# Turning tiles on VectorE and ScalarE instead of TensorE in a layer-normalised graph network

**Trace summary.** How to read it: one execution, slowest core, us unless ns; L and a number is a source line. 1 busy time by engine, 2 the same in 40 slices (tenths; PEclk the granted TensorE clock), 3 DMA queues, 4 the chain that set the end, 5 groups by cost and what they waited for, 6 DMA issues and landing times.

```text
span 1439.6 us, 16425 instructions
## 1 busy us (share of the span) xinstructions
PE 1408.5 (98%) x6884; PEld 477.5 (33%) x6884; DVE 520.5 (36%) x928; ACT 102.9 (7%) x251; POOL 0.2 (0%) x4
## 2 busy tenths in 40 slices
PE   5899999999999999999999999999999999999998
PEld 1233333333333333333333333333333333333332
DVE  6211222221312222233577633431422405010888
ACT  1000000000000000000032111110110101010133
POOL 0000000000000000000000000000000000000000
PEclk9999999999999999999999999999999999999999
DMA  9999999999999999999799999999999999978994
GB/s 391 421 421 421 420 421 421 421 421 380 422 384 355 420 394 362 374 378 347 296 386 422 421 422 420 407 362 397 381 357 422 356 415 366 417 284 302 412 421 160
DMA packets 78553, 554.25 MB, mean 385 GB/s; under 512 B 8720, under 2 KB 10896, under 8 KB 11408
## 3 DMA queue, kind: packets, MB, share of 16 engines
q1 hardware_dynamic: 78480, 553.20, 95.6%
HBM read 551.07 MB, written 2.10 MB: 384 GB/s over the span
## 4 chain that ended last, share of the span: by engine, by line
PE 94%; DMA 5%; DVE 0%; SPq 0%; issue 0%; DVEq 0%
PE acc L708 54%; PE acc L713 35%; DMA raw<-in_blocks 5%; PE ps L761 1%; PE ps L755 1%; PE ps L757 1%; PE ps L735 1%; PE ps L723 1%; PE ps L767 0%; SPq L388 0%; DVE zh L626 0%; SPq L379 0%; DVE n L609 0%; DVE n L632 0%; DVE h_new L637 0%
## 5 line engine op out<-in xcount | busy, mean ns | idle before, releaser
L708 PE MATMUL acc<-raw,y 128*64 128x512 f32 x3584 | 780.9, 593 | 1.9 <-DMA raw<-in_blocks 1.9
L713 PE MATMUL acc<-raw,y 128*64 128x512 f32 x2560 | 572.3, 596 | 22.1 <-DMA raw<-in_blocks 22.1
L708 PEld LDWEIGHTS acc<-raw,y 128*64 128x64 f32 x3584 | 255.2, 137 | 501.4 <-issue 497.3
L713 PEld LDWEIGHTS acc<-raw,y 128*64 128x64 f32 x2560 | 178.6, 137 | 380.4 <-issue 340.9
L539 DVE TENSOR_TENSOR part<-acc,part 64x512 f32<-64x512 f32 x186 | 127.5, 685 | 247.1 <-PE acc L713 227.8
L540 DVE COPY part<-acc 64x512 f32<-64x512 f32 x19 | 13.0, 684 | 335.0 <-PE acc L708 330.3
L548 DVE TENSOR_TENSOR part<-acc,part 64x512 f32<-64x512 f32 x178 | 123.1, 692 | 6.2
L557 DVE TENSOR_TENSOR part<-acc,part 128x512 f32<-128x512 f32 x91 | 63.0, 692 | 171.1 <-PE acc L708 171.1
L415 ACT ACTIVATE st<-st 128x4 f32<-128x4 f32 x16 | 3.3, 205 | 695.8 <-DVE st L593 695.8
L423 ACT COPY mt<-ps 64x256 f32<-64x256 f32 x32 | 11.8, 368 | 380.4 <-PE ps L735 377.3
L430 ACT ACTIVATE r<-ps,bias 128x256 f32<-128x256 f32 x32 | 15.2, 474 | 148.1 <-PE ps L757 148.1
(11 more groups left out here) (63 smaller groups left out, 270.7 us busy)
## 6 DMA issues: line engine op xcount, KB each, us to landing
raw<-in_blocks SPq DMA_DIRECT2D x523, 1024.0 KB, 10.8
out_x<-x1w SPq DMA_DIRECT2D x16, 128.0 KB, 9.3
x1w<-in_x SPq DMA_DIRECT2D x1, 1024.0 KB, 7.7
x1w<-in_x SPq DMA_DIRECT2D x1, 512.0 KB, 5.6
x1w<-in_x SPq DMA_DIRECT2D x1, 384.0 KB, 3.4
mt<-in_staged SPq DMA_DIRECT2D x1, 262.0 KB, 21.4
consts<-in_consts SPq DMA_DIRECT2D x1, 256.0 KB, 23.6
x1w<-in_x SPq DMA_DIRECT2D x1, 160.0 KB, 2.3
```

The costliest lines, as they stand in the source:

```text
L708: last = nc.tensor.matmul(bank[side, :], (y13, y2)[half][:, u["k"], kt, :], moving, start=opens and kt == 0, stop=closes and kt == KT - 1)
L713: last = nc.tensor.matmul(bank[side, :], (y13, y2)[half][:, u["k"], kt, :], moving, start=opens and kt < 2, stop=closes and kt >= KT - 2)
```

**Old kernel.**

| | before |
|---|---|
| median of 3 runs | 1441.18 us (1439.96 to 1441.92) |
| the profiled execution's own time | 1441.33 us |
| its span in the profile | 1439.6 us |
| PE busy | 1408.5 us (98%) |
| DVE busy | 520.5 us (36%) |
| ACT busy | 102.9 us (7%) |
| DMA, mean | 385 GB/s, queue busy 95.6% |
| adjacency blocks loaded | 523 |
| chain that ended last | PE 94%, DMA 5% |

**Task.**

```python
def ggc(x, adj, W, wih, whh, bih, bhh):            # a gated graph layer, 64 channels
    m = adj @ (x @ W)
    i_r, i_z, i_n = split(m @ wih.T + bih, 3)
    h_r, h_z, h_n = split(x @ whh.T + bhh, 3)
    r, z = sigmoid(i_r + h_r), sigmoid(i_z + h_z)
    n = tanh(i_n + r * h_n)
    return (1 - z) * n + z * x

h = relu(layernorm(x))                             # product 1 multiplies this
x = x + (adj @ h) @ weight
h = relu(layernorm(x))                             # y2: product 2, state of the first gated layer
h3 = relu(ggc(h, adj, W1, ...))                    # y3: product 3, state of the second
return x + relu(ggc(h3, adj, W2, ...))
```

**Modification.**

`turn` leaves TensorE. VectorE transposes y2 by squares of 32 x 32 into a new tile `yt` and ScalarE puts the squares in their places with eight copies. The residual is transposed in the same way (`lay`, `laid`, sixteen copies) once the row's y2 is made; the last row's is held back 30 us in the plan. The new state goes back through TensorE for the first four rows of the middle part only; for the other twelve VectorE transposes it (`unturn`) and ScalarE spreads the squares with a ReLU in sixteen instructions (`spread`). The plan lets the gates start when both the sum and the turned state are there. Its rule for ending a row's product 2 now counts states made, where it counted gates issued.

```diff
+SQUARE = 32
+BACKS = 4
-US = {... "turn": 0.65, ... "turned": 1.5, ...}
+US = {... "turn": 0.6, ... "turned": 2.6, "lay": 0.6, "laid": 3.8, "unturn": 0.6, "spread": 3.8, "rest": 30.0, ...}
 # Plan.do_step, after the gates of a row:
                 if product == 2:
-                    self.step(at, "back", arg)
                     self.later(at, "act", "halves", arg, US["halves"])
+                    if sum(p == 2 for p, _ in self.gates[:arg]) < BACKS:
+                        self.step(at, "back", arg)
+                    else:
+                        self.gates_free = at
+                        self.later(at, "dve", "unturn", arg, US["unturn"], lambda at: self.later(
+                            at, "act", "spread", arg, US["spread"], lambda at: self.opened(arg, at, free=False)))
 # Plan.ready:
-        if any(p > 1 and self.left[p, row] == 1 for p in PRODUCTS[kind]) and self.issued <= len(self.gates) - SUMS:
-            return NEVER
+        for p in PRODUCTS[kind]:
+            if p > 1 and self.left[p, row] == 1 and (self.stated, self.issued)[p - 2] <= len(self.gates) - SUMS:
+                return NEVER
 # ScalarE:
             def turned(e):
-                for s, side in enumerate(SIDES):
-                    nc.scalar.copy(piece(mt[e % SUMS][:C, :], s), packed(ps_h[side, :]))
-                nc.scalar.copy(x1[:, row, :, :].rearrange("p k c -> p (k c)"), ps_x1).then_inc(g_turned, 1)
+                for h in range(C // SQUARE):
+                    for at in SQUARES:
+                        last = nc.scalar.copy(to[SQUARES[h], :, at], of[at, :, h, :])
+                last.then_inc(g_turned, 1)
+            def laid(row):
+                act.wait_ge(x_lay, row + 1)
+                for s in range(2):
+                    for h in range(C // SQUARE):
+                        for at in SQUARES:
+                            last = nc.scalar.copy(to[SQUARES[2 * s + h], :, at], of[at, s, h, :, :])
+                last.then_inc(x_laid, 1)
+            def spread(e):
+                act.wait_ge(g_back, FIRST_LAYER[e] + 1)
+                for s in range(2):
+                    for h in range(C // SQUARE):
+                        for q, at in enumerate(SQUARES):
+                            last = nc.scalar.activation(to[at, s, h, :, :], of[SQUARES[2 * s + h], q, :, :], ACT.Relu)
+                last.then_inc(y3_ready, 1)
 # VectorE:
+            def lay(row):
+                dve.wait_ge(y2_ready, row + 1)
+                nc.vector.transpose(sq[...], x1[:, row, ...]).then_inc(x_lay, 1)
+            def turn(e):
+                dve.wait_ge(y2_ready, GATES[e][1] + 1)
+                if FIRST_LAYER[e] >= 2:
+                    dve.wait_ge(g_turned, FIRST_LAYER[e] - 1)
+                nc.vector.transpose(yt[FIRST_LAYER[e] % 2][...], y2[:, GATES[e][1], ...]).then_inc(g_turn, 1)
+            def unturn(e):
+                dve.wait_ge(g_state, e + 1)
+                dve.wait_ge(x_laid, NB)
+                dve.wait_ge(y3_ready, FIRST_LAYER[e])
+                nc.vector.transpose(sq[...], h_new[:, :]).then_inc(g_back, 1)
 # TensorE:
-            def turn(e):
-                for of, to in ((y2, ps_h), (x1, ps_x1)):
-                    for c in range(KT // 2):
-                        two = of[:, row, 2 * c:2 * c + 2, :].rearrange("p k f -> p (k f)")
-                        last = nc.tensor.transpose(to[:, c * P:(c + 1) * P], two, ident)
-                last.then_inc(g_turn, 1)
             def gates(e):
-                    if GATES[e - 1][0] == 2:
-                        pe.wait_ge(y3_ready, FIRST_LAYER[e - 1] + 1)
             def back(e):
                 pe.wait_ge(g_state, e + 1)
+                if FIRST_LAYER[e]:
+                    pe.wait_ge(y3_ready, FIRST_LAYER[e])
```

More of the change, by code:

```diff
@@ L19 @@
 SUMS = 3
+SQUARE = 32
+BACKS = 4
 WEIGHTS_LOAD, WEIGHTS_ROW = 60, 4
 FIRST = ((15, 16), (12, 15), (8, 12), (0, 8))
-US = {"double": 3.46, "single": 1.74, "block": 2.49, "landing": 2.2, "project": 0.6, "turn": 0.65, "gates": 1.55,
-      "back": 0.45, "flush": 0.75, "norm": 3.6, "root": 0.5, "h": 0.8, "turned": 1.5, "reset": 0.5, "argument": 0.95,
+US = {"double": 3.46, "single": 1.74, "block": 2.49, "landing": 2.2, "project": 0.6, "turn": 0.6, "gates": 1.55,
+      "back": 0.45, "flush": 0.75, "norm": 3.6, "root": 0.5, "h": 0.8, "turned": 2.6, "lay": 0.6, "laid": 3.8, "unturn": 0.6, "spread": 3.8, "rest": 30.0, "reset": 0.5, "argument": 0.95,
       "update": 0.95, "keep": 0.95, "tanh": 0.5, "state": 0.95, "y3": 0.5, "halves": 1.0, "hop": 0.2, "begin": 9.0, "inputs": 8.0}
@@ L48, in __init__ @@
         self.gates_free = 0.0
-        self.issued = 0
+        self.issued = self.stated = 0
         self.known = {2: {}, 3: {}}
         self.held = {}
+        self.joins = {}
         self.left = Counter({(p, r): NB for p in (1, 2, 3) for r in range(NB)})
@@ L77, in ended, with joined, opened @@
         else:
-            self.step(at, "gates", self.gates.index((product, row)))
-    def opened(self, e, at):
+            self.joined(self.gates.index((product, row)), at, 1 + (product == 2))
+    def joined(self, e, at, parts):
+        self.joins.setdefault(e, []).append(at)
+        if len(self.joins[e]) == parts:
+            self.step(max(self.joins[e]), "gates", e)
+    def opened(self, e, at, free=True):
         self.known[3][self.gates[e][1]] = at
-        self.gates_free = at
+        if free:
+            self.gates_free = at
     def do_step(self, at, stage, arg):
@@ L88, in do_step, with known @@
         if stage == "project":
+            def known(at):
+                self.known[2][arg] = at
+                self.later(at + US["rest"] * (arg == NB - 1), "dve", "lay", arg, US["lay"],
+                           lambda at: self.later(at, "act", "laid", arg, US["laid"]))
             def h(at):
-                self.later(at, "dve", "h", arg, US["h"], lambda at: self.known[2].update({arg: at}))
+                self.later(at, "dve", "h", arg, US["h"], known)
             self.later(after, "dve", "norm", arg, US["norm"], lambda at: self.later(at, "act", "root", arg, US["root"], h))
-        elif stage == "turn":
-            self.later(after, "act", "turned", arg, US["turned"])
         elif stage == "back":
@@ L101, in state @@
             def state(at):
+                self.stated += 1
                 if product == 2:
-                    self.step(at, "back", arg)
                     self.later(at, "act", "halves", arg, US["halves"])
+                    if sum(p == 2 for p, _ in self.gates[:arg]) < BACKS:
+                        self.step(at, "back", arg)
+                    else:
+                        self.gates_free = at
+                        self.later(at, "dve", "unturn", arg, US["unturn"], lambda at: self.later(
+                            at, "act", "spread", arg, US["spread"], lambda at: self.opened(arg, at, free=False)))
             def update(at):
@@ L174, in use, with turned @@
                     if product == 2:
-                        self.do_step(max(self.free["pe"], begin - US["turn"]), "turn", len(self.gates) - 1)
+                        def turned(at, e=len(self.gates) - 1):
+                            self.later(at, "act", "turned", e, US["turned"], lambda at: self.joined(e, at, 2))
+                        self.later(max(self.free["pe"], begin - US["hop"]), "dve", "turn", len(self.gates) - 1, US["turn"], turned)
         self.order["pe"].append(("use", len(self.uses)))
@@ L272, in build @@
         dev = sb("dev", [P, KT, C])
+        yt = [sb(f"yt{i}", [P, KT, C]) for i in range(2)]
         sq = sb("sq", [P, KT, C])
@@ L288, in build @@
         ps_r, ps_z = ps[:, 0, :B // 2], ps[:, 0, B // 2:]
-        ps_nh, ps_y3 = ps[:, 1, :B // 2], ps[:, 1, B // 2:]
+        ps_nh = ps[:, 1, :B // 2]
         ps_ni = ps[:, 2, :B // 2]
-        ps_h, ps_x1 = ps[:, 3, :B // 2], ps[:, 3, B // 2:]
+        ps_y3 = ps[:, 3, B // 2:]
         ps_x = ps[:, 2:, :P]
@@ L294, in build @@
         SIDES = (slice(0, C), slice(C, P))
+        SQUARES = [slice(i, i + SQUARE) for i in range(0, P, SQUARE)]
         def piece(ap, s):
@@ L354, in build @@
         y2_ready = sem("y2_ready")
+        x_lay = sem("x_lay")
+        x_laid = sem("x_laid")
         g_turn = sem("g_turn")
@@ L417, in turned @@
             def turned(e):
-                product, row = GATES[e]
                 act.wait_ge(g_turn, FIRST_LAYER[e] + 1)
@@ L421, in turned @@
                     act.wait_ge(g_state, e - SUMS + 1)
-                for s, side in enumerate(SIDES):
-                    nc.scalar.copy(piece(mt[e % SUMS][:C, :], s), packed(ps_h[side, :]))
-                nc.scalar.copy(x1[:, row, :, :].rearrange("p k c -> p (k c)"), ps_x1).then_inc(g_turned, 1)
+                of = yt[FIRST_LAYER[e] % 2][:, :, :].rearrange("p k (h f) -> p k h f", f=SQUARE)
+                to = mt[e % SUMS][:C, :].rearrange("p (k n) -> p k n", k=KT)
+                for h in range(C // SQUARE):
```

(43 more changed lines are left out.)

**Estimate beforehand.** The prediction took TensorE to bound the kernel where the change acts. From 1441.2 us it took 13.9 us for turns and ways back removed and gave back 3 us for the DMA: 1430 us, range 1424 to 1441 us.

**Outcome.** Run time went down by 1.3%.

The changed kernel takes 1423.24 us (1422.29 to 1424.8, four runs) against 1441.08 us on the same chip: 17.8 us less, ratio 0.9874, 95% interval 0.9863 to 0.9886.

A forecast was written before the change was run, and what follows sets the result against it.

The forecast's parts named there:

- TensorE bounds the middle part: From 732 to 1345 us TensorE is busy all the time, so work leaving it there leaves the chain.
- A turn at 0.59 us and a way back at 0.37 us, 13.9 us in all: Middle part, TensorE: removing 16 turns saves 9.4 us and 12 of 16 ways back 4.4 us, in all 13.9 us.
- VectorE and ScalarE have room: In the fullest stretch, 268 us, ScalarE is busy for 41 us and VectorE for 125, so both can take the work.
- 3 us given back to the DMA: From 732 to 1000 us DMA share is 1.00, leaving room for some 7 us; 3 us of gain is lost.
- Blocks loaded twice because the way back comes later, at worst eight: Strongest way to slower: eight second loads in the full stretch, 20 us waiting, about 1447 us; chance of slower 0.12.

**Why the prediction fell short.**

The change was forecast at 1430 us (1424 to 1441); 1423.24 us lies 0.8 us under the range. The direction and what bounds the kernel were right; of the sum, one gain was sized nearly 4 us too small and one loss of 3 us did not come. Both errors point the same way, and together they make up the 7 us between forecast and result.

**TensorE bounds the middle part: right.** It was busy for all of 732 to 1345 us before and is after. Its busy time fell by 18.4 us, the span by 18.7 us.

**A turn at 0.59 us and a way back at 0.37 us, 13.9 us in all: the mis-sized term.** These prices were read from the chain's rows for the transposes alone. The main cause of the measured gain is that TensorE no longer leaves the block matmuls for these stages, and each such trip costs 0.15 us more than its rows show; the chain books that under the first block matmuls afterwards. The start times of the block matmuls on either side give 0.739 us for a turn and 0.520 us for a way back. One turn stood right behind a way back and one right behind the gates, which takes 0.45 us off: 16 x 0.739 + 12 x 0.520 - 0.45 = 17.6 us, beside a measured gain of 17.8 us. Four tenths of a turn's cost, 0.30 us, is fixed. It is the price of going from the blocks' stationary tiles of 128x64 to another shape and back, 0.15 us for each change. With 64 idle transposes added to the changed kernel as 16 trips, its order of blocks untouched, the time rose by 12.6 us; as 64 trips by 26.5 us, for the same transposes. Idle trips whose matmuls kept 128x64 tiles had no fixed part, while ordinary matmuls of the kernel with 64x128 or 64x64 tiles, which transpose nothing, have one of 0.30 us. With only the turns moved, the kernel took 1430.12 us, against 1441.49 us before on the same chip.

**VectorE and ScalarE have room: right.** Estimated were 0.43 us for a VectorE transpose, 2.3 us for a state's copies and 4.0 us for a way back; measured are 0.43 to 0.44 us, 8 x 0.296 = 2.4 us and 16 x 0.254 = 4.1 us. ScalarE's busy time more than doubled to 229 us, and in the middle part TensorE never waited for it. The Trainium skill, in "VectorE: DVE Perf Modes", The three transpose paths, says that VectorE transposes blocks of 32x32 and not a whole 128x128. The rows here fit that: behind each VectorE transpose stand eight or sixteen ScalarE copies of 32 partitions.

**3 us given back to the DMA: did not come.** The full DMA share from 732 to 1000 us was read as a limit on the gain. The DMA did go up, from 410 to 421 GB/s, but TensorE waited for no block there, because blocks land ahead of their use. The smallest lead of a landing on the block's first matmul shrank from 8.4 to 2.6 us and held. With 11 slots for blocks in place of 13 (one run) it fell to 0.1 us, TensorE stopped five times at blocks that had just landed, and the middle part took 2.6 us longer. So the limit exists and the change came close to it. The forecast compared rates and left out the stock.

**Blocks loaded twice because the way back comes later, at worst eight: three came, for another reason.** The way back did come later, by 3.8 us where 3.7 were forecast: from the start of the new state to the end of its last copy it takes 7.9 us, against 4.1. Loads rose from 523 to 526. But the kernel with only the turns moved, whose ways back all stay on TensorE, loads 526 as well. So the later way back cost no load; which part of the rest of the change brings the three, the moved turns or the plan's new rules, no run tells.

**What to carry to other kernels.**

On a saturated TensorE, price a short excursion by start times in the stream around it, from before the interruption to well after it, and not by the busy time or the chain share of its own instructions. A stage whose stationary tile has another shape than the stream's had a fixed price per trip here (0.30 us): fewer trips with more in each, two such stages side by side, or a trip moved away whole save more than shorter trips. A DMA at its full rate took nothing back as long as blocks still landed ahead of their use; read that lead, not the share, and know that each such gain spends some of it.

**What the runs showed of the hardware.**

- Going from 128x64 stationary tiles to 128x128, 64x128 or 64x64 and back costs TensorE 0.30 us beside the work, 0.15 us for each change of shape, with no wait involved: idle transposes of a constant paid it too, six transposes in one trip paid it once (0.956 us), and a turn straight behind 64x64 tiles paid 0.15 us less. Around a turn it stands in four places: the first transpose starts 0.523 us after the last block record where the next pair would follow after 0.423; the second comes 0.164 us after it where the others come after 0.109; the first block record follows the last transpose after 0.202 us; and the second pair of blocks after 0.473.
- A float32 matmul stands as two records in the trace: two half-wide ones (128x64) side by side with 512 columns take 0.429 us for each pair of records, and with 128 columns 0.109 us. A float32 transpose of 128x128 stands as one record, also 0.109 us. So turning a tile by half-wide matmuls, 0.873 us for a trip, is dearer than by four transposes, 0.739 us, though it has no fixed price.
